# Routed expert blocks as plain fp32 products, with weights fetched per block by expert number

## The chip, the cores and the metric

One core of one Trainium2 chip runs the program. The metric is device time of one execution in microseconds (us), where less is better. A difference under about 1% is about what a measurement of this kernel cannot tell from no change.

## What is computed

The input is x [64, 5000]. The program makes 16 masked projections of it (1,024 tokens of width 128), adds an attention within groups of 16 tokens, and then a mixture of experts on the normed tokens `t`: two shared experts on every token, and two of eight routed experts for each token, weighted by the softmax of the router.

```python
h = tok(x, weight, bias, mask)              # [64, 16, 128]
h = h + attn(layernorm(h))
t = layernorm(h).reshape(1024, 128)
shared = sum(gelu(t @ sw1[n].T + sb1[n]) @ sw2[n].T for n in range(2)) + sb2.sum(0)
probs = softmax(t @ gate_w.T + gate_b); top_v, top_i = top_k(probs, 2)
cw = zeros_like(probs).at[rows, top_i].add(top_v)
oe = gelu(t @ rw1[e].T + rb1[e]) @ rw2[e].T + rb2[e]    # e = 0..7, hidden width 512
out = h + shared + einsum('etd,te->td', oe, cw)
```

## The kernel before

The work runs in stages. First 39 chunks of weights (1.12 MB each) stream in, VectorE masks them and TensorE multiplies (to about 114 us). Then comes the attention (to about 130 us), and then the mixture of experts, which is what the change touches. All orders are written out by hand, one program for each engine, with semaphores between them.

**Router.** TensorE transposes the normed tokens (`t_transposed(q)`, two halves, L915) and multiplies them with the first layer of shared expert 0 (`up(0)`, L981). `router_logits` (L998) makes the logits of all eight tiles, after which VectorE chooses two experts per token (`choose`, L722 to L734). TensorE counts places (L1006, L1008), VectorE works out where each of the 2,048 (token, expert) pairs goes (`assign`, L741 to L781), TensorE turns that into lists (L1016), and `addresses` (L786 to L792) writes the row numbers `src` and `dst`. Pairs are sorted by expert into NB = 23 blocks of 128 rows; a block has one expert. 

**Weights of the routed experts.** SyncE loads all eight experts at about 114 us (`w_raw`, 16 DMAs of 256 KB, L328) and the first-layer biases copied to all partitions (`bias_rows`, 2 MB, L330). fp32 values are split in two parts: ScalarE rounds to fp32r (`high_parts(e)`, L438), VectorE subtracts for the rest (`low_parts(e)`, L712). The 16 pieces of 128x512 of each engine stand between the router's steps in the two engines' programs. The products of a block are then made of fp32r parts: high times high, high times low, low times high.

**Blocks.** GpSimd gathers the token rows of a block from DRAM with an indirect DMA (`gather(b)`, L401, ten ahead) and scatters the results back (`scatter(b)`, L408). TensorE and VectorE first read the 23 expert numbers into registers (L1092, L842). For each block then:

- TensorE transposes the rows (`t_block`, L1053); ScalarE and VectorE split them (L535, L807).
- TensorE makes the first layer with the tokens as stationary operand, three products of 512 columns (`block_up`, L1063 to L1065), so the hidden values stand in rows: VectorE adds the bias (L814), ScalarE takes the gelu (L541), TensorE transposes four tiles (`block_turn`, L1072), ScalarE and VectorE split again (L547, L821).
- TensorE makes the second layer, eight products (`block_down`, L1086, L1087); VectorE adds its two halves into `y_rows` (`block_out`, L827).

The loop on TensorE takes `t_block(b+2)`, `block_up(b+1)`, `block_turn(b)` and `block_down(b-1)` in each turn. `last_up` (L1036) puts the four products of the last quarter of the shared first layer into turns 9, 12, 15 and 18.

**End.** The shared second layer (`down(k)`, L988) stands in columns. After the blocks TensorE turns it into rows and adds the second-layer biases (`base_turned(q)`, L1116 and L1117), and between the two halves it makes `down(LAST)`. SyncE waits for all scatters and loads the pairs (`y_in`, four DMAs of 256 KB, L340). VectorE adds base and residual (L863) and then both weighted pairs of every tile (16 instructions, L868); SyncE stores four pieces (L344).

## Time and profile before

| | us |
|---|---|
| median of 3 runs | 244.99 (244.18 to 245.68) |
| the profiled execution, its own time | 245.21 |
| its span, first to last instruction | 243.3 |
| TensorE busy (matmul) | 189.9 |
| VectorE busy | 180.2 |
| ScalarE busy | 69.7 |
| GpSimd busy | 58.5 |

The span is what the views of the trace count in; 1.91 us of the execution's time lie around it. Busy shares are means over stages with different limits, so the stage of the change is read by itself: TensorE's matmul busy time in it, what each engine waits for, and the order in which the engines hand on.

### The profile page before, as it was taken

The page shows a single profiled execution, that of the slowest core. Times are in us where ns is not written, and L with a number is a line of the kernel's source. Part 1 is how long each engine was busy: PE and PEld are TensorE (multiplying, and loading weights), DVE is VectorE, ACT ScalarE, POOL GpSimd, SP SyncE. Part 2 cuts the span into 40 slices and gives each one's busy share as a digit, 9 for nine tenths or more (in the row PEclk, how much of TensorE's full clock was granted, in tenths as well). Part 3 has the DMA queues.
Part 4 walks back from the last instruction along what each step waited for, and adds up shares of the span by engine and source line. Part 5 has one row for each costly group of instructions (what it writes and reads, how often), then busy time and mean ns, then how long its engine had stood idle before and what let it go on. Part 6 is the DMA issues. An engine that isn't in the chain of part 4 may idle for free.

```text
span 243.3 us, 3243 instructions
## 1 busy us (share of the span) xinstructions
PE 189.9 (78%) x957; PEld 101.3 (42%) x957; DVE 180.2 (74%) x289; ACT 69.7 (29%) x139; POOL 58.5 (24%) x76
## 2 busy tenths in 40 slices
PE   0499776677667766788897999729899999998950
PEld 0123211111111111123785644216798888886430
DVE  0897888788888888897798499925978777783126
ACT  2000000000000000001697968405556666650010
POOL 5050000000000000011030000674477777645000
PEclk9999999999999999999999999977999999999785
DMA  6999999999999999995998100011011122200502
GB/s 218 358 426 424 424 424 423 424 424 424 424 424 423 421 424 423 421 398 219 304 410 359 48 0 1 22 44 43 26 53 47 52 48 55 57 23 32 183 0 86
DMA packets 12830, 57.43 MB, mean 236 GB/s; under 512 B 2337, under 2 KB 3369, under 8 KB 7945
## 3 DMA queue, kind: packets, MB, share of 16 engines
q1 hardware_dynamic: 10898, 54.25, 55.3%
q0 software_dynamic: 1472, 3.02, 4.6%
q8 instruction: 6, 0.10, 0.2%
q10 hardware_dynamic: 448, 0.02, 0.1%
q14 instruction: 6, 0.05, 0.1%
HBM read 54.72 MB, written 2.56 MB: 235 GB/s over the span
## 4 chain that ended last, share of the span: by engine, by line
PE 40%; DMA 30%; DVE 21%; ACT 3%; issue 3%; DVEq 2%; SPq 0%; ACTq 0%
DMA ring<-tiles_dram 27%; PE psum L881 8%; DVE ring L284 7%; PE psum L1086 5%; PE psum L1072 4%; DVE w L712 3%; DMA rest_tile<-rest_dram 2%; PE psum L1063 2%; PE psum L988 2%; PE psum L1065 2%; PE psum L1064 2%; PE psum L1087 2%; DVEq L842 2%; PE psum L1117 1%; PE psum L1036 1%
## 5 line engine op out<-in xcount | busy, mean ns | idle before, releaser
L284 DVE TENSOR_TENSOR ring<-ring 128x2048 f32<-128x2048 f32 (+2 forms) x44 | 89.9, 2059 | 13.8 <-DMA ring<-tiles_dram 13.8
L881 PE MATMUL psum<-ring 128*64 128x512 f32 x312 | 77.2, 618 | 23.9 <-DVE ring L284 23.8
L881 PEld LDWEIGHTS psum<-ring 128*64 128x64 f32 x312 | 19.9, 139 | 81.9 <-DVE ring L284 55.6
L401 POOL DMA_INDIRECT t_rows<-t_dram,src x23 | 25.1, 1089 | 31.8 <-DVE dst L792 25.1
L441 ACT ACTIVATE h_rows<-psum 128x512 f32<-128x512 f32 x1 | 0.6, 597 | 109.5 <-PE psum L881 109.5
L408 POOL DMA_INDIRECT y_dram<-y_rows,dst x23 | 23.0, 998 | 17.2 <-DVE y_rows L827 12.9
L1086 PE MATMUL psum<-w,a_hi 128*128 x92 | 25.5, 354 | 1.7 <-DVE y_rows L827 1.7
L284 POOL TENSOR_TENSOR ring<-ring 128x512 f32<-128x512 f32 x1 | 1.7, 1719 | 92.3 <-DMA ring<-tiles_dram 92.3
L821 DVE TENSOR_TENSOR a_lo<-psum,a_hi 128x512 fp32r<-128x512 f32 x23 | 15.9, 692 | 7.4 <-ACT a_hi L547 7.3
L1087 PE MATMUL psum<-w,a_lo 128*128 x92 | 20.5, 223 | 0.0
L547 ACT ACTIVATE a_hi<-psum 128x512 fp32r<-128x512 f32 x23 | 13.8, 598 | 18.9 <-PE psum L1072 18.9
L1086 PEld LDWEIGHTS psum<-w,a_hi 128*128 128x128 f32 x92 | 17.3, 188 | 3.3 <-issue 3.1
L1087 PEld LDWEIGHTS psum<-w,a_lo 128*128 128x128 f32 x92 | 17.6, 191 | 1.0 <-issue 1.0
L814 DVE TENSOR_TENSOR g_pre<-psum,bias_rows 128x512 f32<-128x512 f32 x23 | 15.8, 687 | 1.8 <-PE psum L1065 0.9
L988 PE MATMUL psum<-act,sw 128*128 128x512 f32 x32 | 15.9, 650 | 0.0
L541 ACT ACTIVATE g<-g_pre 128x512 f32<-128x512 f32 x23 | 14.4, 626 | 2.8 <-DVE g_pre L814 2.8
L1072 PE MATMUL psum<-ident,g 128*128 128x128 f32 x92 | 14.4, 280 | 0.5 <-ACT g L541 0.4
L1072 PEld LDWEIGHTS psum<-ident,g 128*128 128x128 f32 x92 | 11.5, 143 | 4.3 <-ACT g L541 1.1
L1053 PE MATMUL psum<-ident,t_rows 128*128 128x128 f32 x23 | 6.9, 301 | 6.5 <-DVE tb_lo L807 4.0
L807 DVE TENSOR_TENSOR tb_lo<-psum,tb_hi 128x128 fp32r<-128x128 f32 x23 | 6.6, 287 | 7.0 <-issue 3.4
L981 PE MATMUL psum<-t_cols,sw 128*128 128x512 f32 x24 | 11.1, 599 | 0.8 <-ACT t_cols L503 0.8
L1063 PE MATMUL psum<-w,tb_hi 128*128 x23 | 11.6, 502 | 0.0
(158 smaller groups left out, 224.7 us busy)
## 6 DMA issues: line engine op xcount, KB each, us to landing
ring<-tiles_dram SPq DMA_DIRECT2D x37, 1120.0 KB, 11.8
w_raw<-experts_dram SPq DMA_DIRECT2D x16, 256.0 KB, 5.5
bias_rows<-routed_b_dram SPq DMA_DIRECT2D x1, 2048.0 KB, 11.5
sw<-experts_dram SPq DMA_DIRECT2D x2, 512.0 KB, 12.1
y_in<-y_dram SPq DMA_DIRECT2D x4, 256.0 KB, 3.6
ring<-tiles_dram SPq DMA_DIRECT2D x3, 256.0 KB, 10.7
ring<-tiles_dram SPq DMA_DIRECT2D x1, 608.0 KB, 10.7
ring<-tiles_dram SPq DMA_DIRECT2D x1, 512.0 KB, 11.6
```

Of the source, the lines that this page charges most:

```text
L284: return eng.tensor_tensor(w, w, m, ALU.mult)
L401: eng.indirect_dma_start(out=t_rows[:, b, :], out_offset=None, in_=t_dram[:, :], in_offset=bass.IndirectOffsetOnAxis(ap=src[:, b:b + 1].bi ...
L408: eng.indirect_dma_start(out=y_dram[:, :], out_offset=bass.IndirectOffsetOnAxis(ap=dst[:, b:b + 1].bitcast(U32), axis=0), in_=y_rows[:, b, ...
L541: eng.activation(g[:, b % 2, :], g_pre[:, b % 2, :], ACT.Gelu).then_inc(b_gelu, 1)
L814: eng.tensor_tensor(g_pre[:, b % 2, :], banks[b % 2][:, :], bias_rows[:, bass.ds(e, FF)], ALU.add).then_inc(b_biased, 1)
L821: eng.tensor_tensor(a_lo[:, b % 2, :], banks[2 + b % 2][:, :], a_hi[:, b % 2, :].bitcast(F32), ALU.subtract).then_inc(b_split, 1)
L881: return eng.matmul(banks[n // 2][el * B:(el + 1) * B, :], tile[0:parts, P:W0], tile[0:parts, c:c + 512], start=start, stop=stop)
L988: mm = eng.matmul(banks[4 + k % 2][:, :], sw[:, x, FF + fb * P:FF + (fb + 1) * P], act[:, k % 2, fb * HALF:(fb + 1) * HALF], start=x == 0 ...
L1063: eng.matmul(o, hi, w1[:, bass.ds(e, FF)], start=True, stop=False)
L1072: mm = eng.transpose(banks[2 + b % 2][:, fb * P:(fb + 1) * P], g[:, b % 2, fb * P:(fb + 1) * P], ident[:, :])
L1086: eng.matmul(bank[:, 0:2 * P], a_hi[:, b % 2, cols], both, start=fb == 0, stop=False)
L1087: mm = eng.matmul(bank[:, 0:P], a_lo[:, b % 2, cols], w2[:, bass.ds(e + fb * P, P)], start=False, stop=fb == FB - 1)
```

## The change

1. The fp32r splits go: `high_parts`, `low_parts`, `t_block_high`, `t_block_low`, `block_high`, `block_low`, `block_turn`, `block_bias`, `bias_rows` and the 16 early weight loads.
2. A block's first layer is four fp32 products with the weights as stationary operand and 128 tokens as moving one, so hidden values stand in columns; ScalarE takes the gelu of each 128x128 piece from PSUM with the bias as a per-partition operand (four instructions). The second layer is four fp32 products of 128 columns that give rows.
3. The weights of a block (512 KB) are loaded by SyncE into a ring of four, with the expert's number read into a register just before each load. A load into a place waits for `block_down` of the block four before. TensorE and VectorE read no registers.
4. The biases of all blocks come from one small product (`bias_of_blocks`).
5. The router's logits are made in two halves, the first ahead of `up(0)`; the shared products are cut into quarters and their order changes.
6. The shared second layer is made in rows (four quarters of 128 tokens, 16 products), with the biases as ten more rows (`last_biases`); quarters of it and the four last first-layer products stand in the turns of the block loop.
7. At the end VectorE adds the pairs of tiles 0 to 3 as before, while TensorE adds h and the pairs of tiles 4 to 7 with diagonal matrices of their weights (`diag`, made by ScalarE), and ScalarE copies and stores them. ScalarE's queue issues two of the four loads of pairs.
8. GpSimd keeps the two bounds of its indirect DMAs in registers set once.

```diff
-LAST_UP = (9, 12, 15, 18)
-CW_TURN = (5, 7)
+DOWN1_TURN, CW_TURN, DOWN2_TURN, BASE_TURN = (0, 1), (2, 3), (4, 5, 6, 7), 8
+LAST_UP = (9, 11, 13, 15)
+DIAG_TURN = (4, 5, 6, 7, 8, 10, 12, 14)
+WRING = 4
...
             eng.wait_ge(h_summed, 2)
-            for e in range(NR):
-                for part in range(2):
-                    eng.dma_start(weights_raw(part, e), experts[NS + e, :, part * FF:(part + 1) * FF])\
-                       .then_inc(w_loaded[e][part], 16)
...
+            eng.wait_ge(experts_known, 1)
+            for b in range(NB):
+                e = eng.value_load(e_at[0:1, b:b + 1], min_val=NS, max_val=NX - 1)
+                after(eng, b_down, b - WRING + 1)
+                eng.dma_start(w[:, b % WRING, :], experts[bass.ds(e, 1)].rearrange("a p c -> (a p) c"))\
+                   .then_inc(w_loaded[b % WRING], 16)
...
             def block_gelu(b):
...
+                for fb in range(FB):
+                    cols = slice(fb * P, (fb + 1) * P)
+                    n = eng.activation(g[:, b % 2, cols], banks[b % 2][:, cols], ACT.Gelu,
+                                       bias=block_b1[:, fb, b:b + 1])
...
+            eng.wait_ge(scattered, 16 * NB)
+            for n in (1, 3):
+                load_pairs(eng, n)
+            eng.wait_ge(base_done[1], 1)
+            eng.activation(out_sb[:, HT[1], :], tiled(banks[5][:, :]), ACT.Copy).then_inc(half_ready, 1)
...
+            def block_up(b):
+
+                after(eng, b_gelu, b - 1)
+                if b == 0:
+                    eng.wait_ge(gelu_done, FB * LAST)
+                eng.wait_ge(w_loaded[b % WRING], 16 * (b // WRING + 1))
+                eng.wait_ge(tb_copied, b + 1)
+                for fb in range(FB):
+                    mm = eng.matmul(banks[b % 2][:, fb * P:(fb + 1) * P], w[:, b % WRING, fb * P:(fb + 1) * P],
+                                    tb[:, b % 2, :], start=True, stop=True)
+                mm.then_inc(b_up, 1)
...
+                for fb in range(FB):
                     mm = eng.matmul(banks[6][:, 0:P], g[:, b % 2, fb * P:(fb + 1) * P],
+                                    w[:, b % WRING, FF + fb * P:FF + (fb + 1) * P], start=fb == 0, stop=fb == FB - 1)
                 mm.then_inc(b_down, 1)
...
+            for b in range(-2, NB):
+                if 0 <= b + 1 < NB:
+                    block_up(b + 1)
                 if b + 2 < NB:
                     t_block(b + 2)
+                if b in DOWN1_TURN:
+                    down(1, 2 + DOWN1_TURN.index(b))
                 if b in CW_TURN:
                     cw_turned(CW_TURN.index(b))
+                if b in DOWN2_TURN:
+                    down(2, DOWN2_TURN.index(b))
+                if b == BASE_TURN:
+                    last_biases(0, True).then_inc(base_done[0], 1)
                 if b in LAST_UP:
+                    up(LAST, LAST_UP.index(b))
+                if b >= 0:
+                    block_down(b)
...
+            for n in range(4):
+                down(LAST, n)
+            last_biases(1, False)
+            for n in range(4):
+                eng.matmul(banks[5][:, n * P:(n + 1) * P], ident[:, :], h2[:, 4 + n, :], start=False, stop=False)
+            eng.wait_ge(diag_ready, len(DIAG_TURN))
+            for piece in (1, 3):
+                eng.wait_ge(y_loaded[piece], 16)
+                for t in range(*OUT_PIECES[piece]):
+                    n = t - TILES // 2
+                    for k in range(TOPK):
+                        mm = eng.matmul(banks[5][:, n * P:(n + 1) * P], diag[:, k, n, :], y_in[:, TOPK * t + k, :],
+                                        start=False, stop=(t, k) == (TILES - 1, TOPK - 1))
```

How the order moves on the engines. TensorE around the router, before (L915 transposes the second half of the tokens, L981 is the shared first layer, L998 the logits, L1006 the first product of the places):

```order
L915 MATMUL psum<-ident,h_rows 128x128
L981 MATMUL psum<-t_cols,sw 128x512 x2
L998 MATMUL psum<-gate_w_sb,t_cols 128x8 [waits t_copied1,small_loaded0]
L998 MATMUL psum<-gate_w_sb,t_cols 128x8 x7
L981 MATMUL psum<-t_cols,sw 128x512 [waits gelu_done,t_copied1]
L981 MATMUL psum<-t_cols,sw 128x512 [waits gelu_done] x3
L1006 MATMUL psum<-sel,lower 128x72 [waits sel_ready]
```

and after (L859 is the transpose, L925 the shared first layer, L944 the logits):

```order
L944 MATMUL psum<-gate_w_sb,t_cols 128x8 [waits t_copied0,small_loaded0]
L944 MATMUL psum<-gate_w_sb,t_cols 128x8 x3
L925 MATMUL psum<-t_cols,sw 128x512 [waits sw_loaded0]
L859 MATMUL psum<-ident,h_rows 128x128 [waits t_ready1_12]
L859 MATMUL psum<-ident,h_rows 128x128
L859 MATMUL psum<-ident,h_rows 128x128 [waits t_ready1_34]
L859 MATMUL psum<-ident,h_rows 128x128
L925 MATMUL psum<-t_cols,sw 128x512
L944 MATMUL psum<-gate_w_sb,t_cols 128x8 [waits t_copied1,small_loaded0]
L944 MATMUL psum<-gate_w_sb,t_cols 128x8 x3
```

Behind the transposes of the second half stood two shared products and the logits of eight tiles; now one shared product and the logits of four tiles stand there.

TensorE in one turn of the block loop, before:

```order
L1053 MATMUL psum<-ident_86,t_rows_85 128x128 [waits tb_split,gathered9]
L1063 ISA [waits tb_split,b_biased]
L1063 MATMUL psum<-w1_51,tb_hi_81 128x512
L1064 ISA
L1064 MATMUL psum<-w1_51,tb_hi_81 128x512
L1065 MATMUL psum<-w1_51,tb_lo_82 128x512
L1072 MATMUL psum<-ident_86,g_84 128x128 [waits b_gelu,b_split]
L1072 MATMUL psum<-ident_86,g_84 128x128 x3
```

(then four times a pair of L1086 and L1087), and after, a turn without and the start of one with a shared product (L993 is the first layer, L983 the transpose, L1004 the second layer, L925 the shared product):

```order
L993 MATMUL psum<-tb_74,w_51 128x128 [waits tb_copied,w_loaded0,b_gelu]
L993 MATMUL psum<-tb_74,w_51 128x128 x3
L983 MATMUL psum<-ident_78,t_rows_77 128x128 [waits tb_copied,gathered13]
L925 MATMUL psum<-t_cols_73,sw_52 128x512 [waits cw_copied,gelu_done]
L1004 MATMUL psum<-w_51,g_76 128x128 [waits b_gelu,y_ready]
```

A block now has eight products and one transpose, and its first product waits for its weights.

SyncE before has the 16 loads behind one wait:

```order
L328 DMA w_raw<-experts_dram 128x512 [waits h_summed]
L328 DMA w_raw<-experts_dram 128x512 x15
L330 DMA bias_rows<-routed_b_dram 128x4096
L334 DMA t_dram<-h_rows 128x512 [waits t_ready0_34,t_ready0_12]
L334 DMA t_dram<-h_rows 128x512 [waits t_ready1_34,t_ready1_12]
```

and after (e_at holds the numbers; the second DMA is the next block's):

```order
L319 DMA t_dram<-h_rows 128x512 [waits t_ready1_34,t_ready1_12]
L325 TENSOR_LOAD e_at [waits experts_known,h_summed]
L325 ISA x2
L327 ISA
L327 DMA w<-experts_dram 128x1024
L325 TENSOR_LOAD e_at
L325 ISA x2
L327 ISA
L327 DMA w<-experts_dram 128x1024
```

The stores of the tokens come first now, and each of 23 loads has a register read of its own ahead of it.

## Rows read from the trace of the kernel before

**Rows 1.** Windows: us, busy (count) of PE, PEld, DVE, ACT, POOL; PEclk, DMA, GB/s.

```profile
163.50:224.00 60.50, 58.22 (x390) 49.30 (x390) 44.93 (x96) 34.35 (x75) 38.51 (x39) 0.97 0.17 43
226.00:227.00 1.00, 1.00 (x2) 0.50 (x2) 0.69 (x1) 0.00 (x0) 0.00 (x0) 0.50 0.00 0
```

**Rows 2.** Timeline of the router: start us, us, engine, line, operation.

```profile
136.43 1.85 PE L998 MATMUL psum<-gate_w_sb,t_cols 128*128 128x8 f32 x16
138.13 3.68 PE L981 MATMUL psum<-t_cols,sw 128*128 128x512 f32 x8
...
141.54 1.28 DVE L712 TENSOR_TENSOR w<-w_raw,w 128x512 fp32r<-128x512 f32 x2
...
142.75 0.16 DVE L741 TENSOR_SCALAR n_up<-psum 128x8 int32<-128x8 f32 x1
...
149.64 0.26 DVE L778 TENSOR_SCALAR e_at<-e_sum 128x24 int32<-128x24 f32 x2
...
150.02 1.29 DVE L712 TENSOR_TENSOR w<-w_raw,w 128x512 fp32r<-128x512 f32 x2
...
151.97 0.18 DVE L792 SCALAR_TENSOR_TENSOR dst<-ids,spare 128x24 int32<-128x24 f32 x1
152.07 2.49 DVE L712 TENSOR_TENSOR w<-w_raw,w 128x512 fp32r<-128x512 f32 x4
153.14 1.36 POOL L401 DMA_INDIRECT t_rows<-t_dram,src  x1 [25.09 <-DVE dst L792]
```

**Rows 3.** VectorE's register reads, L842: count, ns min/median/max, first and last start.

```profile
L842 DVEq FUSED_REGOPS  x23: 183/183/222, 155.8 to 162.3; - x23
...
L842 DVEq TENSOR_LOAD <-e_at x1: 2314/2314/2314, 153.5 to 153.5; - x1
```

**Rows 4.** Timeline of TensorE: the first block, and two in a row.

```profile
163.48 0.79 PE L1063 MATMUL psum<-w,tb_hi 128*128 x1
...
212.18 0.47 PE L1063 MATMUL psum<-w,tb_hi 128*128 x1
...
214.30 0.48 PE L1063 MATMUL psum<-w,tb_hi 128*128 x1
```

**Rows 5.** Timeline of the end, all engines.

```profile
222.87 0.42 DVE L827 TENSOR_REDUCE y_rows<-psum 128x128 f32<-128x256 f32 x1 [1.27 <-PE psum L1087]
...
224.07 0.97 POOL L408 DMA_INDIRECT y_dram<-y_rows,dst  x1 [0.73 <-DVE y_rows L827]
...
226.32 1.74 SPq L340 DMA_DIRECT2D y_in<-y_dram  x4
...
235.59 0.69 DVE L863 TENSOR_TENSOR base<-psum,h 128x512 f32<-128x512 f32 x1 [8.65 <-PE psum L1117]
...
237.61 3.90 SPq L344 DMA_DIRECT2D out_dram<-out_sb  x4
```

**Rows 6.** Timeline of TensorE: rates of fp32 products, two instructions each.

```profile
125.10 0.97 PEld L961 LDWEIGHTS psum<-hn,attn 128*128 128x128 f32 x8
...
222.62 0.30 PEld L1116 LDWEIGHTS psum<-ident,sh_cols 128*128 128x128 f32 x2
...
223.04 0.29 PEld L1117 LDWEIGHTS psum<-rb,cw_cols 8*128 8x128 f32 x2
```

**Rows 7.** ScalarE's copy of 128x128 out of PSUM, L535, ns min/median/max.

```profile
L535 ACT ACTIVATE tb_hi<-psum x23: 247/270/280, 159.3 to 214.7; 128x128 fp32r<-128x128 f32 x23
```

**Rows 8.** Timeline of GpSimd in the block loop.

```profile
200.67 1.03 POOL L401 DMA_INDIRECT t_rows<-t_dram,src  x1 [0.31 <-issue]
202.00 1.01 POOL L408 DMA_INDIRECT y_dram<-y_rows,dst  x1 [0.31 <-issue]
```

**Rows 9.** The weight loads, L328 (256 KB each, 16 in a row): issue to landing.

```profile
DMA to landing us min/median/max: 2.6/5.5/7.1
```

**Rows 10.** The gathers, L401: issue to landing.

```profile
DMA to landing us min/median/max: 2.5/2.8/3.9
```

**Rows 11.** The loads of pairs, L340 (256 KB each, four in a row): issue to landing.

```profile
DMA to landing us min/median/max: 3.2/3.6/3.9
```

More of the change, by code:

```diff
@@ L574, in _ @@
+            for b in range(-1, NB):
+                if b + 1 < NB:
                     block_gelu(b + 1)
-                if b == -1:
-                    shared_out(0)
                 if b in CW_TURN:
@@ L1091, in _ @@
[L1091 to L1094 removed]
+                    mm = eng.matmul(banks[6][:, 0:P], g[:, b % 2, fb * P:(fb + 1) * P],
+                                    w[:, b % WRING, FF + fb * P:FF + (fb + 1) * P], start=fb == 0, stop=fb == FB - 1)
```

403 lines of the change are left out of this document (161 added, 242 removed).

## The prediction

> **What bounds the kernel now.** I read the windows first, to see which engine fills the stretch that the change touches. From 163.50 to 224.00 TensorE is busy 58.22 of 60.50 us, at a mean granted clock of 0.97 [rows 1]: the block loop is TensorE's, and a block that carries nothing else takes 214.30 - 212.18 = 2.12 us [rows 4]. Next the timelines of the two ends of the loop, because there TensorE does not set the pace. Ahead of it, the router's chain hands on to the first gather at 153.14 [rows 2], but the first block's product starts at 163.48 only [rows 4]. What stands between is the reading of registers: VectorE's queue takes 2.31 us to load 23 numbers, and then 23 steps of 0.18 us, the last at 162.3 [rows 3]. Behind the loop, the last `y_rows` is written by 223.29 and the span ends at 243.3: 20.0 us, in which the loads of pairs start at 226.32 but VectorE's base is ready only at 235.59 + 0.69 = 236.28 [rows 5], since TensorE has turned both halves and made the last shared product.
>
> So there are three terms: when the first block starts, how long 23 blocks take, and what follows the last.
>
> **First term: the start, 163.5 to 153.7.** Both engines' register reads leave TensorE's and VectorE's queues, so the start falls back to whichever comes last of gather, weights and TensorE's own work.
>
> *Gather.* The logits: behind the second half's transposes one product of 512 columns less, 3.68 / 4 = 0.9 us at most (I take 0.85, as the row holds the last one's drain) [rows 2], and 8 of 16 instructions of logits less, half of 138.13 - 136.43 = 1.70, so 0.85 [rows 2]. That is 1.7 us. Between `choose` and `assign` the two L712 (141.54, 1.28 us) go; the places' products take their time instead, about 0.5 us of the 1.2 between them and 142.75, so 0.6 us are saved [rows 2]. Ahead of `addresses` the second pair of L712 (1.29 us) goes, and two small VectorE instructions of about 0.2 us are added where two of `g_sh` move away: 1.2 us saved [rows 2]. First gather at 153.14 - 1.7 - 0.6 - 1.2 = 149.6. It lands 2.5 to 3.9 us later [rows 10]; with 3.3 it is there at 152.9.
>
> *TensorE's own work.* The product of the lists ended about when L778 began, 149.64 [rows 2]; the first two of these savings, 2.3 us, bring it to 147.3. Behind it three shared products (2.6), four bias products (0.9) and eight quarter products (1.8, rate below) give 152.6. So the gather decides; then transpose 0.1, VectorE's copy and two hand-overs 0.6: first product at 153.7, 9.8 us earlier than 163.48.
>
> *Weights.* The expert numbers came at 149.64 + 0.26 [rows 2]; 2.3 us earlier and one small instruction later is 147.7. Then one register read, steps of 0.2 and an issue of 0.4 (1.74 / 4, rows 5), and a landing of 512 KB. The old loads of 256 KB landed in 2.6 to 7.1 us [rows 9]; the first is one that had the engines to itself, the last one with 15 others around it. Twice the bytes can cost nothing or double the 2.6, so 2.6 to 7.1 is the bound and 3.2 to 4 what I take, near the short end, since the DMA engines are only 0.17 busy in the loop [rows 1]. The first weights are there by 152.9: not late.
>
> **Second term: 23 blocks, 56.1 us instead of 59.8.** A fp32 product of 128x128 by 128 columns is two instructions, each with a weight load; eight loads take 0.97 us, of which the last is 0.19, so (0.97 - 0.19) / 7 = 0.111 a load and 0.223 a product [rows 6]. No row shows a run of such products that add up in one place, as the second layer has them. The cheap end is this 0.223; the dear end is the L1116 and L1117 rows, where a product of the same size starts 0.42 us after the last one, at full clock [rows 6]. I take 0.223: within each of those pairs the loads stand 0.11 apart too, and only from one line to the other, where the stationary operand has 8 rows instead of 128, is there a gap. Both layers of a block keep 128 rows.
>
> - 184 products x 0.223 = 41.0
> - 23 transposes x 0.11 = 2.5, eight of `cw` 0.9
> - six quarters of the shared second layer, 24 x 0.223 = 5.4
> - biases of one half, 4 x 0.223 plus 0.2 us for the change to ten rows and back = 1.3
> - four shared products of 512 columns at 0.86 = 3.4
> - waits: 0.6 at the start until the second block's copy, 0.5 at the end for the last gelu, 0.5 until `y_rows`
>
> The sum is 56.1, so the last `y_rows` stands at 153.7 + 56.1 = 209.8. A turn without extras lasts 1.9 us. What could be later than TensorE in a turn:
>
> *ScalarE* has four gelus per block. A 128x128 copy takes 0.27 us [rows 7]; with a bias I take 0.33, and no overlap gives 1.3 us. It has 0.11 + 0.89 + 0.89 + 0.11 = 2.0 us between the end of `block_up(b)` and the start of `block_down(b)`. Hidden, with 0.5 us to spare; the last shared gelus come in turns that TensorE's own extra product makes 0.86 us longer. *VectorE* has two copies of 128x128, under 0.7 us.
>
> *SyncE.* Per block: one register read, 0.2 us of steps [rows 3], an issue of 0.4 [rows 5], and it holds the next read until the wait for `b_down` is over. The row has one read of 23 numbers in 2.31 us [rows 3], so one number costs 0.10 us if the time goes by number and 2.31 if it is fixed. Neither end is excluded. Up to about 1.2 us the cycle of SyncE stays under 1.9 us and costs nothing; I take a value in that lower part, since VectorE's read waits in a busy queue and 23 numbers can't be free. The Trainium skill, "DMA: Bandwidth & Descriptors", section on latency and other measured facts, gives `tensor_load` a floor of about 600 ns; by it SyncE's cycle would be an estimated 1.2 us, and the sum stays. No row here shows a single read.
>
> *The ring.* The weights of block b are issued when `block_down(b-4)` ends and wanted two turns later, 3.8 us in the tightest turns (16 to 22). A landing of 3.2 just fits and one of 4 costs 0.1 us a turn, about 0.6 in all; I add 0.5 us for it.
>
> *GpSimd* issues 46 indirect DMAs, 1.0 us and a gap of 0.31 each [rows 8]: 60.3 us from 149.6, if it never waits. It would begin the last scatter at 208.6, 1.2 us ahead of the last `y_rows`, so it is the second bound. The bounds kept in registers can shorten its gap by a few hundredths or not; I leave 0.31. The first gather took 1.36 us beside VectorE's later L712 [rows 2], later ones 1.03 [rows 8]; with L712 gone I take 1.0. The Trainium skill ("SBUF — State Buffer", section "SBUF: two separate sides") says that GpSimd can't write its descriptors while VectorE holds the port they share. The 1.36 beside L712 agrees; by that page the copies of the loop, which read PSUM, would not hold it either, and the sum stays.
>
> *The clock.* The first L1063 takes 0.79 us, a later one 0.47 [rows 4]: after TensorE's wait for registers the clock was at its low level. Now the wait ahead of the first block is half a microsecond, so I cost the whole loop at full clock, 0.97 or better [rows 1].
>
> **Third term: after the last block, 12.6 us instead of 20.0.** From `y_rows` to the first load of pairs stay 226.32 - 223.29 = 3.0 us [rows 5]: 212.8. TensorE meanwhile makes 16 + 4 + 4 products, 5.6 us, ready at about 215, hidden behind the load. Two queues issue the four loads; each lands 3.2 to 3.9 us after its issue [rows 11], and the fourth, issued 1.3 us after the first before [rows 5], goes 0.4 to 0.8 earlier: the second pair is there 4.5 us after the first issue, 217.3. TensorE then has four products. The clock fell to 0.50 at 226 after just such bias products [rows 1], so I take 0.45 each, 1.8; ScalarE's copy and hand-overs 0.8; from the issue of a store to the end 243.3 - 241.1 = 2.2 [rows 5], and 0.3 for twice the size. 217.3 + 1.8 + 0.8 + 2.5 = 222.4. VectorE's half has eight instead of the 16 instructions that stood between 236.3 and 241.1, four of them behind the second pair: 1.2 us after 217.3, so it ends at 221.
>
> **The sum.** Span 222.4 + 0.5 for the ring = 222.9; with the 1.91 us around the span 224.8, and I say 225. Against the profiled execution's 245.21 that is -20.4: 9.8 from the start, 3.7 - 0.5 from the blocks, 7.4 from the end. The median of the runs, 244.99, is 0.2 us from the profiled execution's time, so the forecast stands for it too.
>
> **Rivals.**
>
> 1. *SyncE becomes the bound.* If a read costs 2.3 us whatever it reads, its cycle is 2.3 + 0.2 + 0.4 = 2.9 us; the 23rd load is issued at 147.7 + 23 x 2.9 = 214.4, lands at 218, and the last block still needs 4 us (two layers 1.8, gelus 1.3, hand-overs): `y_rows` at 222, so 222 + 12.6 + 1.9 = 237. For it: the only row is 2.31. Against it: that one brought 23 numbers.
> 2. *Weights land late.* At the median of the old loads, 5.5 us [rows 9], and 0.1 for the hand-over, a turn can't be under (5.5 + 0.1) / 2 = 2.8 us against a mean of 2.43: 19 turns x 0.37 = 7 us, so 232. For it: gathers and scatters share the engines. Against: the old loads queued behind each other, and these come one per turn, 0.5 MB in 2 us.
> 3. *GpSimd becomes the bound.* If issue and gap take 1.6 us beside the new traffic and VectorE's copies, 46 x 1.6 = 73.6 from 149.6: the last scatter ends at 223.2. The first load of pairs starts 226.32 - 225.04 = 1.3 us later [rows 5], 9.6 us follow (222.4 - 212.8) and 1.9 around the span: 236. For it: issues of 1.36 us were seen [rows 2]. Against: the later ones, 1.0 [rows 8].
> 4. *Slower: the products run one after the other with their weight loads.* In the block loop, if 128-column products that add into the same columns do not overlap, each takes 0.42 us [rows 6]. There are 240 of them (184 in blocks, 24 and 32 shared and last ones): 240 x 0.19 = 46 us more, 271. It decides from 20 / 240 = 0.08 us more per product, 0.31 us. For it: those rows are at full clock. Against it: the other row of the same size.
>
> **Chances.** Forecast 0.66 (220 to 230), rival 1 0.10, rival 2 0.12, rival 3 0.07, rival 4 0.04, and 0.01 for no change. The range 220 to 236 holds the first, rival 2, and about half of rivals 1 and 3; left out are rival 4 and the other halves. Faster by over 1%: 0.95; within 1% (what a measurement can't tell from no change): 0.01; slower: 0.04.
>
> **What would show it.** In the changed kernel's profile: first gather near 149.6 and first block product near 153.7 (later says the router's term is wrong); L993's weight loads 0.11 us apart; a bare turn of 1.9 us; SyncE's single read under 1.2 us; who ends TensorE's wait at L993 (DMA w: rival 2, or 1 if SyncE's queue is never idle); GpSimd's idle time before its last scatters, small but there (none: rival 3); the loads of pairs starting near 213 and the last product about 6 us later. Wrong altogether if the granted clock stays at half in the loop.

## The result

The changed kernel takes 236.09 us, the median of four runs (235.52 to 236.56), where the kernel before took 245.11 in the same session. The ratio is 0.963 (0.959 to 0.967): faster by 3.7%, where 8% was forecast. The profiled execution took 236.56 us with a span of 234.8. Some executions run slower at a lower clock whatever the kernel, so ratios leave out runs over 1.5% above the fastest of their kernel. The same kernel measured once more later gave 234.17 us and a ratio of 0.948 (0.941 to 0.955); its profile shows another moment at which the clock falls and other landings of the weights. So gains of a kernel are read from its trace first, and from ratios of several per cent only.

### The profile after

The router's chain and the first blocks, from the timeline of the changed kernel (start, duration, engine, line, and in brackets how long the engine had been idle and who ended it):

```profile
140.45 0.17 DVE L714 TENSOR_SCALAR n_up<-psum 128x8 int32<-128x8 f32 x1 [0.27 <-PE psum L955]
...
148.53 0.18 DVE L764 SCALAR_TENSOR_TENSOR dst<-ids,spare 128x24 int32<-128x24 f32 x1
148.78 3.65 SPq L327 DMA_DIRECT2D w<-experts_dram  x4
149.62 1.25 POOL L392 DMA_INDIRECT t_rows<-t_dram,src  x1 [21.39 <-DVE dst L764]
...
155.38 0.33 PE L983 MATMUL psum<-ident,t_rows 128*128 128x128 f32 x1 [2.45 <-DMA t_rows<-t_dram,src]
156.28 2.04 PE L993 MATMUL psum<-tb,w 128*128 128x128 f32 x8 [0.57 <-DVE tb L775]
...
159.01 2.04 PE L993 MATMUL psum<-tb,w 128*128 128x128 f32 x8 [0.48 <-DVE tb L775]
...
163.59 1.06 PE L993 MATMUL psum<-tb,w 128*128 128x128 f32 x8
```

The router's steps come 2.3 us earlier at L714 (142.75 in [rows 2]) and 3.4 us earlier at L764 (151.97 there). The first gather starts at 149.62, 3.5 us earlier than at 153.14 in [rows 2], and the first block's products at 156.28, 7.2 us earlier than the 163.48 of [rows 4]. But TensorE has waited 2.45 us for the first gather: it lands at 155.34, 5.7 us after its start, and four weight loads of 512 KB each are issued from 148.78 on, in the 3.65 us of the row of SyncE's queue. The first eight products take 2.04 us; those of the third block take 1.06. The windows say why:

```profile
core 0: us, PE busy (x) PEld busy (x) DVE busy (x) ACT busy (x) POOL busy (x), PEclk, DMA share, GB/s
155.00:156.00 1.00, 0.33 (x1) 0.14 (x1) 0.16 (x1) 0.00 (x0) 0.88 (x1) 0.88 1.01 320
156.00:162.00 6.00, 5.24 (x23) 4.90 (x24) 0.72 (x3) 2.05 (x8) 4.47 (x6) 0.50 0.41 145
162.00:184.00 22.00, 21.76 (x191) 21.26 (x191) 4.44 (x16) 10.46 (x36) 15.56 (x16) 0.99 0.70 210
184.00:221.60 37.60, 33.37 (x257) 29.89 (x257) 8.10 (x29) 19.30 (x64) 20.55 (x21) 1.00 0.68 206
```

Read the columns PEclk and DMA share. From 156 to 162 the granted clock is 0.50, the lower of the two levels, 1.2 GHz; the trace has it low from 155.8 to 162.6. From 184 on the clock is full, yet TensorE is idle 4.2 of 37.6 us; in [rows 1] it had been busy 58.22 of 60.50. And the DMA engines, 0.17 busy there, are now 0.7 busy from 162 to the end of the loop: the change reads weights only for blocks that run, but it reads them inside the loop.

The chain that ended last, from 199.4 to 212.2, one loose stretch and one tight one (start, duration, what the chain was in):

```profile
199.44 1.10 PE psum L993 x8
...
200.63 1.15 ACT g L517 x4
201.78 0.58 issue
202.37 1.13 PE psum L993 x8
...
205.80 1.14 PE psum L993 x8
...
208.19 1.13 PE psum L993 x8
209.32 0.11 PE psum L983
209.43 0.89 PE psum L1004 x8
210.32 0.89 PE psum L993 x8
211.21 0.11 PE psum L983
211.32 0.89 PE psum L1004 x8
```

At 209.32 the loop runs as it was drawn: transpose 0.11, second layer 0.89, first layer 0.89, a turn of 1.89 us. At 199.44, 202.37 and 205.80 it does not. There the first layer of a block waits for its weights, has nothing beside it when it runs, and the four gelus (1.15 us) behind it stand on the chain as well. The view doesn't name the weights: it calls the wait "issue", or puts it down to the gelus, which end last of what it follows. The landing times in the trace do. The load of block 16, issued at 196.86, landed at 202.28; the gelus had ended at 201.78, and the first layer started at 202.37. In blocks 12 to 22 nine of the eleven first layers start within 0.1 us of the landing of their weights. The register reads, the loads of weights (issue, then landing), the gathers and the loads of pairs:

```profile
L325 SPq TENSOR_LOAD <-e_at x23: 263/269/472, 147.8 to 210.9; - x23
...
L327 SPq DMA_DIRECT2D w<-experts_dram x23: 332/333/352, 148.8 to 212.4; - x23
...
DMA to landing us min/median/max: 3.5/5.0/6.4
...
DMA to landing us min/median/max: 2.7/4.9/6.0
...
DMA to landing us min/median/max: 3.4/4.0/4.6
```

A load of weights lands 5.0 us after its issue (line three; 512 KB), and it may not be issued before `b_down` of four blocks earlier, which is only two turns before its block's first layer. A single register read takes 0.27 us (line one). The gathers, 2.8 us in [rows 10], take 4.9 (line four).

The end, from the timeline:

```profile
221.33 0.29 DVE L780 COPY y_rows<-psum 128x128 f32<-128x128 f32 x1 [1.33 <-PE psum L1004]
...
224.99 0.81 SPq L291 DMA_DIRECT2D y_in<-y_dram  x2
225.00 0.86 ACTq L291 DMA_DIRECT2D y_in<-y_dram  x2
...
228.83 2.35 PE L1078 MATMUL psum<-y_in,diag 128*128 128x128 f32 x16 [1.79 <-DMA y_in<-y_dram]
```

From the last `y_rows` at 221.62 to the end at 234.8 there are 13.2 us, where [rows 5] had 20.0. So the change gained 7.2 us of the 9.8 forecast at the start and 6.8 of the 7.4 at the end; the loop, 59.8 us before (163.5 to 223.3), takes 65.3 (156.28 to 221.62), longer than before and 9.2 longer than forecast.

### The profile page after: what moved, and what is told of

Read it like the earlier page. It is cut to its first block, busy times and chain, and to the rows that moved or that the text cites. A ratio compares the mean times of both kernels' runs of the same rounds, so it can differ in the third digit from the quotient of the medians.

```text
span 234.8 us, 3171 instructions
## 1 busy us (share of the span) xinstructions
PE 185.9 (79%) x1092; PEld 111.0 (47%) x1092; DVE 137.2 (58%) x220; ACT 58.9 (25%) x153; POOL 54.3 (23%) x77
## 4 chain that ended last, share of the span: by engine, by line
PE 45%; DMA 33%; DVE 12%; ACT 3%; issue 3%; POOL 1%; SPq 0%; ACTq 0%; POOLq 0%; DVEq 0%
DMA ring<-tiles_dram 25%; PE psum L825 13%; PE psum L993 11%; PE psum L1004 7%; DVE ring L276 6%; PE psum L925 4%; DMA rest_tile<-rest_dram 3%; PE psum L933 3%; DMA t_rows<-t_dram,src 2%; ACT g L517 2%; DMA y_in<-y_dram 2%; PE psum L865 2%; PE psum L859 1%; DMA y_dram<-y_rows,dst 1%; PE psum L983 1%
## 5 line engine op out<-in xcount | busy, mean ns | idle before, releaser
L517 ACT ACTIVATE g<-psum,block_b 128x128 f32<-128x128 f32 x92 | 26.3, 368 | 36.3 <-PE psum L993 36.3
L993 PE MATMUL psum<-tb,w 128*128 128x128 f32 x184 | 27.0, 293 | 5.0 <-ACT g L517 2.4
L399 POOL DMA_INDIRECT y_dram<-y_rows,dst x23 | 23.0, 1000 | 19.8 <-DVE y_rows L780 18.6
L993 PEld LDWEIGHTS psum<-tb,w 128*128 128x128 f32 x184 | 23.9, 203 | 7.0 <-ACT g L517 3.4
L1004 PE MATMUL psum<-w,g 128*128 128x128 f32 x184 | 24.5, 276 | 0.5 <-ACT g L517 0.5
L1004 PEld LDWEIGHTS psum<-w,g 128*128 128x128 f32 x184 | 22.7, 192 | 2.7 <-issue 1.9
L933 PE MATMUL psum<-sw,act 128*128 128x128 f32 x128 | 16.5, 283 | 0.0
L933 PEld LDWEIGHTS psum<-sw,act 128*128 128x128 f32 x128 | 16.0, 201 | 1.0 <-issue 1.0
L925 PE MATMUL psum<-t_cols,sw 128*128 128x512 f32 x32 | 16.0, 606 | 0.0
L499 ACT ACTIVATE act<-psum,shared_b 128x512 f32<-128x512 f32 x12 | 8.2, 686 | 6.4 <-PE psum L925 6.4
L983 PE MATMUL psum<-ident,t_rows 128*128 128x128 f32 x23 | 6.6, 288 | 2.5 <-DMA t_rows<-t_dram,src 2.5
L865 PE MATMUL psum<-ident 128*128 128x128 f32 x60 | 7.7, 275 | 0.0
L865 PEld LDWEIGHTS psum<-ident 128*128 128x128 f32 x60 | 7.2, 192 | 0.0
## 6 DMA issues: line engine op xcount, KB each, us to landing
sw<-experts_dram SPq DMA_DIRECT2D x2, 512.0 KB, 12.1
```

Of the source, the lines that this page charges most:

```text
L399: eng.indirect_dma_start(out=y_dram[:, :], out_offset=bass.IndirectOffsetOnAxis(ap=dst[:, b:b + 1].bitcast(U32), axis=0), in_=y_rows[:, b, ...
L499: eng.activation(act[:, k % 2, fb * HALF:(fb + 1) * HALF], banks[fb][:, :], ACT.Gelu, bias=shared_b[:, c:c + 1]).then_inc(gelu_done, 1)
L517: n = eng.activation(g[:, b % 2, cols], banks[b % 2][:, cols], ACT.Gelu, bias=block_b1[:, fb, b:b + 1])
L865: eng.matmul(banks[bank][:, 0:P], ident[:, :], ident[:, :], start=True, stop=True)
L925: eng.matmul(bank[:, :], sw[:, x, fb * P:(fb + 1) * P], t_cols[:, cols], start=True, stop=True)\
L933: mm = eng.matmul(banks[4 + q][:, n * P:(n + 1) * P], act[:, q, fb * HALF + n * P:fb * HALF + (n + 1) * P], sw[:, x, FF + fb * P:FF + (fb ...
```

## The experiments

Four explanations stood at the outset. A: each load of 512 KB lands about 5 us after its issue, and a ring of four lets it be issued only two turns (3.8 us) ahead of use; with the crowd of the first four loads, which delays the first gather and so lets the clock fall, this is the whole 12 us. B: it is the chain of the four gelus, which also shows on the chain of waits. C: it is GpSimd's queue (the prediction's rival 3). D: the DMA engines are full, so that more loads in flight only land later. Unless said otherwise each kernel is the changed kernel with the one edit shown.

### A ring of eight

```diff
-WRING = 4
+WRING = 8
```

> Ring of eight places instead of four, nothing else. Theory A (a weight load lands 5.0 us after its issue at the median, but is wanted two bare turns, 3.8 us, after it, so turns wait for weights): the waits of TensorE at the first layer of blocks 12 to 22, about 6 us in all, go; time 236 - 6 = 230 us, bare turns 1.9 us to the end. Side effect under A: eight loads stand ahead of the first gather, which may land up to 2 us later. Rival B (the waits come from the four gelus of 1.15 us between the two layers, whatever the weights do): time stays 236 within 1 us. Rival C (DMA engines are full): landing grows with the depth, and the time stays.

Measured: 230.96 us (230.43 to 231.09), ratio 0.941 (0.937 to 0.945). The chain of waits in the same stretch of the loop:

```profile
205.18 0.89 PE psum L993 x8
206.07 0.11 PE psum L983
206.18 0.89 PE psum L1004 x8
207.07 0.89 PE psum L993 x8
```

Every turn is the tight one, 1.89 us (205.18 to 207.07), and the gelus are off the chain, with the same four gelus in each turn: B falls. GpSimd has the same 46 issues in a shorter loop: C falls. From the first product of block 12 to that of block 22 there are 21.54 us, against 26.86 in the changed kernel: 5.3 us. The loads of weights land neither sooner nor later (median 4.9 us), so D falls as well; they are only asked for sooner. The start gets worse, though, since eight loads now crowd it. From the same view of this kernel:

```profile
151.16 7.47 DMA t_rows<-t_dram,src
...
159.63 2.05 PE psum L993 x8
```

The second gather lands 7.47 us after its start (5.8 in the changed kernel), the second block starts at 159.63 instead of 159.01, and the clock is low from 157.3 to 164.1. The ring's worth is 5.3 us by the trace and, by its ratio of 0.941 against the changed kernel's two, 0.948 (below) and 0.963, 0.7 to 2.2 points.

### Idle products to keep the clock

Ten products of the identity are made ahead of the wait for the first gather.

```diff
-                eng.wait_ge(gathered[b], 16)
+                if b:
+                    eng.wait_ge(gathered[b], 16)
                 if b == 0:
                     eng.wait_ge(bias_copied, 1)
+                    for _ in range(10):
+                        eng.matmul(banks[7][:, 0:P], ident[:, :], ident[:, :], start=True, stop=True)
+                    eng.wait_ge(gathered[b], 16)
```

> Ten products of 128 columns on a constant, written to a place nobody reads, stand ahead of TensorE's wait for the first gather. Theory: the clock falls to its low level at 155.9 because TensorE waits 2.5 us for the gather, and costs 3 us until 162.4; with the products it stays high, the first layer of blocks 0 and 1 takes 0.9 us each instead of 2.0; time 236 - 3 = 233 us at most, less if the weight ring gives part of it back. Rival: the clock falls anyway from the gaps between blocks 0 and 1; time stays.

Measured: 229.44, 230.15, 231.98 and 235.93 us; the first three give a ratio of 0.940 (0.932 to 0.947). The profile is that of the 235.93 run:

```profile
157.98 0.33 PE L987 MATMUL psum<-ident,t_rows 128*128 128x128 f32 x1 [0.91 <-DMA t_rows<-t_dram,src]
```

In it the first block ran at full clock (1.13 us for its eight products, from 155.94 on), but then TensorE waited 0.91 us for the second gather, and the clock fell at about 158.8 all the same. The mean granted clocks of the four runs, in the order above, are 1.00, 0.997, 0.993 and 0.985, and those of the changed kernel's first four 0.981 to 0.985: in the shorter runs the clock was down for less time or not at all. They lie 4.1 to 6.6 us under that kernel's first median, more than the 2.7 us that the clock cost in its trace. They have no profile, so where the rest came from is not known.

### Weights paced by the gathers

```diff
                 after(eng, b_down, b - WRING + 1)
+                if b >= 2:
+                    eng.wait_ge(gathered[b - 2], 16)
```

> From the third on, each weight load also waits for the gather of the block two before it, so only two loads stand beside the first gather. Theory (the first gather lands 5.7 us after its start because 2 MB of weights share the DMA engines with it, 0.9 busy): it lands after about 4 us, the first block starts 1.5 us earlier, and TensorE's wait is short enough that the clock may stay high: 231 to 235 us. Rival (a gather into rows at that moment takes 5.7 us by itself): first block at 156.3 as before, 236 us.

Measured: 232.13 us (231.07 to 232.43), ratio 0.946 (0.940 to 0.950), span 230.5. With two loads instead of four ahead of it, the first gather lands 4.5 us after its start instead of 5.7, and the first product starts at 155.34, 0.9 us sooner. The weights land in a median of 4.6 us instead of 5.0. The clock still fell, for less time (0.50 from 155.7 to 159.2): the third block starts 5.9 us after the first, against 7.31. The crowd of loads is a cause of the late gather, then, but the forecast's 3.3 us is out of reach even with two.

### All three together

```diff
-WRING = 4
+WRING = 8
...
+                if b >= 2:
+                    eng.wait_ge(gathered[b - 2], 16)
...
+                    for _ in range(10):
+                        eng.matmul(banks[7][:, 0:P], ident[:, :], ident[:, :], start=True, stop=True)
```

> The three edits together: ring of eight, paced loads, products ahead of the first block. If the three losses (weights late 6 us, clock 3 us, first gather 1.5 us) are separate and complete, 236 - 10.5 = 225.5 us, which is what was forecast; if one bound hides behind another, GpSimd's 46 issues of 1.31 us from 149.6 hold the last scatter to 209.9 and the time to 224 at least.

Measured: 226.01 us (225.9 to 227.43), ratio 0.923 (0.918 to 0.928), span 224.3. Windows of this kernel, columns as above:

```profile
156.00:184.00 28.00, 27.53 (x238) 26.38 (x238) 5.83 (x20) 14.46 (x50) 21.43 (x22) 1.00 0.92 309
184.00:212.20 28.20, 27.71 (x231) 26.11 (x230) 7.27 (x26) 17.28 (x57) 19.06 (x19) 1.00 0.60 172
```

and the first blocks in its timeline:

```profile
155.75 1.13 PE L999 MATMUL psum<-tb,w 128*128 128x128 f32 x8 [0.57 <-DVE tb L777]
...
157.47 1.13 PE L999 MATMUL psum<-tb,w 128*128 128x128 f32 x8 [0.47 <-DVE tb L777]
...
160.33 1.06 PE L999 MATMUL psum<-tb,w 128*128 128x128 f32 x8
```

The clock is 1.00 over the whole loop and TensorE is idle 1.0 us of 56.2. The loop takes 56.4 us, from 155.75 to 212.19; 56.1 had been forecast. The third block starts 4.58 us after the first, not 7.31. The weights still land 5.2 us after their issue: it is hidden, not gone. The time is the forecast's to a microsecond, but in part by luck. The loop, its waits and its clock are now as forecast; the first product still comes 2.0 us late (the first gather lands in 4.2 us, not 3.3), and the end took 12.1 us where 12.6, and 0.5 for the ring, were forecast.

### Half the bytes

Each block loads 256 KB, and the second layer multiplies by the tile of the first; the weights of the second layer are left out.

```diff
-                eng.dma_start(w[:, b % WRING, :], experts[bass.ds(e, 1)].rearrange("a p c -> (a p) c"))\
+                eng.dma_start(w[:, b % WRING, 0:FF], experts[bass.ds(e, 1), :, 0:FF].rearrange("a p c -> (a p) c"))\
...
-                                    w[:, b % WRING, FF + fb * P:FF + (fb + 1) * P], start=fb == 0, stop=fb == FB - 1)
+                                    w[:, b % WRING, fb * P:(fb + 1) * P], start=fb == 0, stop=fb == FB - 1)
```

> The changed kernel with 256 KB a block: only the first-layer weights are loaded, and the second layer multiplies by the same tile (its results are meaningless, its instructions as many and as long). Theory A (5.0 us to landing is mostly bytes on shared DMA engines): landing falls to about 3.5 us, the waits of blocks 12 to 22 go as with the ring of eight, and the first gather lands about 2 us earlier; 228 to 230 us. Rival B (it is a fixed delay of the queue behind gathers and scatters): landing stays at 4.5 us or more and the time at 234 us or more.

Measured: 227.01 us (226.23 to 227.51), ratio 0.920 (0.914 to 0.926), with the ring still of four and no idle products. The loads of weights, issue to landing, and the first transpose and the first three blocks in the timeline:

```profile
DMA to landing us min/median/max: 2.5/2.9/4.1
...
153.31 0.33 PE L983 MATMUL psum<-ident,t_rows 128*128 128x128 f32 x1 [0.45 <-DMA t_rows<-t_dram,src]
...
154.21 1.13 PE L993 MATMUL psum<-tb,w 128*128 128x128 f32 x8 [0.57 <-DVE tb L775]
...
155.92 2.00 PE L993 MATMUL psum<-tb,w 128*128 128x128 f32 x8 [0.47 <-DVE tb L775]
...
160.41 1.06 PE L993 MATMUL psum<-tb,w 128*128 128x128 f32 x8
```

The landing falls from 5.0 to 2.9 us with the bytes, and the first gather is there at 153.3: one cause, the megabytes in flight, does both. The landing of 3.2 to 4 that the forecast took is that of a load of 512 KB with little beside it: the changed kernel's first, issued at 148.78, landed in 3.6 us.

The rows show one thing more. TensorE's wait for the first gather is 0.45 us here, the half microsecond of the forecast, and the clock fell all the same (0.50 from 156.0 to 159.4): the second block's products take 2.00 us, and the third block starts 6.20 us after the first, against 4.58 in the kernel before this one.

### Fewer gathers

Only the first ten blocks gather their rows; blocks 10 to 22 turn the rows of an earlier block again, and the other 13 gathers are left out.

```diff
-                if b + AHEAD < NB:
+                if b + AHEAD < 10:
                     gather(b + AHEAD)
...
-                eng.wait_ge(gathered[b], 16)
+                if b < 10:
+                    eng.wait_ge(gathered[b], 16)
...
-                eng.transpose(banks[7][:, 0:P], t_rows[:, b, :], ident[:, :]).then_inc(tb_turned, 1)
+                eng.transpose(banks[7][:, 0:P], t_rows[:, b % 10, :], ident[:, :]).then_inc(tb_turned, 1)
```

> The changed kernel with only the first ten gathers; blocks 10 to 22 read the rows of blocks 0 to 9 and 0 to 2 again (results meaningless, TensorE's work the same). Theory A (landing of 5.0 us comes from the weights' own bytes and from the ring's rhythm): landings stay near 5.0 and the waits in turns 12 to 22 stay, 236 us within 1. Rival B (gathers on the same DMA engines delay the weights): landings in blocks 0 to 12 fall by 1 us or more and the time by 2 us or more. GpSimd's load halves in both.

Measured: 232.59 us (231.16 to 235.92), ratio 0.941 (0.932 to 0.951). The weights land in a median of 4.6 us instead of 5.0, and from block 12 to block 22 there are 24.5 us, against 26.9 and 25.5 in the changed kernel's two profiles. That is neither of the two outcomes written down. The interval overlaps that of the changed kernel's second measurement (0.941 to 0.955), so the time decides nothing. By the landings the gathers have a small share, about 0.4 us beside the 2.1 us of the second 256 KB, and even that is not certain: the paced kernel showed 4.6 us with all its gathers.

### The pairs on one engine

VectorE adds all 16 tiles' pairs, SyncE issues all loads and stores, and the products of `diag` and of `h2` go.

```diff
-            for n in (0, 2):
+            for n in range(4):
                 load_pairs(eng, n)
...
-            eng.wait_ge(scattered, 16 * NB)
-            for n in (1, 3):
-                load_pairs(eng, n)
-            eng.wait_ge(base_done[1], 1)
-            eng.activation(out_sb[:, HT[1], :], tiled(banks[5][:, :]), ACT.Copy).then_inc(half_ready, 1)
...
-            for n in (0, 2):
+            for n in (0, 2, 1, 3):
                 t0, t1 = OUT_PIECES[n]
...
-            last_biases(1, False)
+            last_biases(1, True).then_inc(base_done[1], 1)
```

> The changed kernel with one part undone: VectorE adds all 16 weighted pairs and both bases, SyncE's queue issues all four loads of pairs and all stores; TensorE makes no products with h and the diagonals. Theory A (the 7 us gained behind the last block come from having the base ready before the pairs land, the second engine is worth little): VectorE needs 16 x 0.31 = 4.9 us from the first landing instead of 2.5, so it ends 1 to 2 us later than the changed kernel, 237 to 238 us. Rival B (the split over two engines carries the gain): 5 us or more, over 241 us.

Measured: 235.76, 236.56, 231.13 and 236.8 us. The times can't be used for a difference this small, but the trace can. Its end in the timeline:

```profile
223.36 1.76 SPq L291 DMA_DIRECT2D y_in<-y_dram  x4
...
231.10 0.61 DVE L807 SCALAR_TENSOR_TENSOR out_sb<-y_in,cw,base 128x128 f32<-128x128 f32 x2
```

From its last `y_rows` (219.98 + 0.29) to the end of the span (234.0) are 13.7 us, against 13.2 in the changed kernel. That 0.5 us is no measure of the second engine yet: the unedited end took 12.1 to 13.3 us in the profiles of nine other kernels here, and 14.6 in the changed kernel's second profile, where the clock was at 0.50. What the trace does rule out is rival B, 5 us or more. Most of the 6.8 us by which the changed kernel's end is shorter came with what stood behind `y_rows` before and no longer does: the turned halves and the last shared product that the base waited for [rows 5].

### Useful products in place of idle ones

The kernel with all three edits, but `down(1, 2)` and `down(1, 3)`, which stood in the turns of blocks 0 and 1, are made ahead of the loop and fill TensorE's wait for the gather; two idle products stay.

```diff
-DOWN1_TURN, CW_TURN, DOWN2_TURN, BASE_TURN = (0, 1), (2, 3), (4, 5, 6, 7), 8
+CW_TURN, DOWN2_TURN, BASE_TURN = (2, 3), (4, 5, 6, 7), 8
...
-                    for _ in range(10):
+                    for _ in range(2):
...
-            down(1, 0)
-            down(1, 1)
+            for n in range(4):
+                down(1, n)
...
-                if b in DOWN1_TURN:
-                    down(1, 2 + DOWN1_TURN.index(b))
```

> Ring of eight and paced loads as before, but instead of ten products nobody reads, the last two quarters of the shared second layer (eight products) stand in TensorE's wait for the first gather, with two idle products behind them, and leave turns 0 and 1. Theory (the loop is TensorE's alone once the weights come in time, so work moved out of it into the wait is gained whole): 226.0 - 8 x 0.223 = 224.2 us. Rival (GpSimd's 46 issues hold the last scatter to 149.9 + 60.3 = 210.2): at least 223.0, so less than 1.8 us is gained, and its idle time before the last scatters goes to nothing.

Measured: 224.66 us (224.04 to 225.38, six runs), ratio 0.909 (0.903 to 0.914), span 223.6. The loop takes 54.7 us, 1.8 less than with ten idle products (56.4), which is the price of the eight products moved, 8 x 0.223. This version is 9.1% below the kernel before, where the change alone gave 3.7 to 5.2%.

### That version without pacing

```diff
-                if b >= 2:
-                    eng.wait_ge(gathered[b - 2], 16)
```

> The best version so far (ring of eight, two quarters of the shared second layer in TensorE's wait for the first gather) without the pacing of the weight loads. Theory (the early weight loads only delay the first gathers): gathers 0 to 2 land 1 to 3 us later, the loop starts later by as much, and TensorE may fall to the low clock: 226 to 229 us. Rival (eight places make the loads' order irrelevant): 224.7 us.

Measured: 226.04 us (225.55 to 228.96), ratio 0.915 (0.907 to 0.924). The second gather lands at 158.3 and TensorE waits 1.13 us for it; the clock stays at 1.00 through the loop. The pacing is worth about 1.4 us by the medians, though the intervals overlap, and in the traces the last `y_rows` stands 1.7 us later without it (212.1 against 210.4).

### That version with the logits late

The first term rests on the logits of each half coming behind that half's own transposes; here they come behind all of `up(0)` again.

```diff
             t_transposed(0)
-            router_logits(0)
+            eng.wait_ge(t_copied[0], 1)
             up(0, 0)
-            t_transposed(1)
             up(0, 1)
-            router_logits(1)
+            t_transposed(1)
             for fb in (2, 3):
                 up(0, fb)
+            router_logits(0)
+            router_logits(1)
```

> The best version so far with one part of the change undone: the logits of all eight tiles stand behind the whole of the first shared product again. Theory (first term of the prediction): the choice of experts and so the first gather come 1.7 us later, at 151.5, and the end with it: 224.7 + 1.7 = 226.4 us. Rival (TensorE's own work sets the start, since it is filled until 155 now): no change.

Measured: 226.45 us (225.99 to 227.0), ratio 0.919 (0.913 to 0.926), 1.8 us above the version it is made from; 1.7 was the forecast's price. In the traces the gather, and with it the last `y_rows`, moves by 1.56. The first gather, in the timeline of this kernel and then of the one it is made from:

```profile
151.08 1.25 POOL L394 DMA_INDIRECT t_rows<-t_dram,src  x1 [22.89 <-DVE dst L766]
```

```profile
149.52 1.25 POOL L394 DMA_INDIRECT t_rows<-t_dram,src  x1 [21.36 <-DVE dst L766]
```

### The changed kernel once more

No edit; on the chip of the last group of runs, to learn how far its own time varies.

> The changed kernel once more, beside the two others on one chip: 236 us if the clock falls at the start of the loop as it did in its four runs; theory says that a run in which it does not fall would be about 3 us shorter.

Measured: 234.17 us (232.94 to 235.7), ratio 0.948 (0.941 to 0.955), span 233.9. The clock fell at 157.6, so that the first block ran at full clock and the second at 0.50, and from block 12 to block 22 there are 25.5 us where the first profile had 26.9. Behind the last `y_rows` there are 14.6 us instead of 13.2, with the clock at 0.50 from 225.9 on. The mechanism is the same, and its price varies by a microsecond or two.

## Why the forecast was wrong where it was

The direction was right and the time too short by 11.1 us (225 against 236.1), 11.9 in spans (222.9 against 234.8). By the forecast's own steps:

| step | forecast | measured |
| --- | --- | --- |
| first gather starts | 149.6 | 149.62 |
| first gather's landing | 3.3 | 5.7 |
| first block's product | 153.7 | 156.28 |
| a bare turn | 1.9 | 1.89 |
| single register read | under 1.2 | 0.27 |
| weights' landing | 3.2 to 4 | 5.0 (the first, 3.6) |
| clock in the loop | 0.97 or better | 0.50 from 155.8 to 162.6, then 1.00 |
| loop, to the last `y_rows` | 56.1 + 0.5 | 65.3 |
| behind it | 12.6 | 13.2 |

**The step that failed** is the one under *Weights*: "3.2 to 4 what I take, near the short end, since the DMA engines are only 0.17 busy in the loop". The 0.17 was measured with the weights' bytes outside the loop. The change puts 23 loads of 512 KB into it, and from 162 on the share is 0.7. The estimate took an occupancy from before and did not add to it the traffic that the change itself brings. Rival 2 had the mechanism and nearly the number (5.5 against 5.0 us), and the bound (2.6 to 7.1) held it. Its price of 7 us was close as well: 0.8 and 5.3 us of waits in the turns 2 to 12 and 12 to 22. It had spread them evenly over 19 turns, but they stand where the turns are barest. Its total of 232 was short because the start, below, was missing from it. Halving the bytes, and a longer ring, each remove those waits.

**The same cause, at the start.** The gather was costed at 3.3 us, from [rows 10], where no loads of weights stood beside it. It took 5.7, which moved the first product by 2.6 us (2.4 for the landing, 0.1 in the steps behind it). And the wait of 2.45 us that this gave TensorE undid "I cost the whole loop at full clock". The clock fell, and the first two turns cost 2.7 us more than at full clock: the third block starts 7.31 us after the first (156.28 to 163.59), against 4.58 in the kernel with all three edits (155.75 to 160.33). The forecast saw that a wait ahead of the first block sets its clock, but had put that wait at half a microsecond, out of the same 3.3. Its step from there to full clock was weak by itself: with half the bytes the wait was 0.45 us, and the low clock still cost 1.6 us (6.20 against 4.58).

**The third term** was 0.6 us short, less than the 1.2 us by which the same end varies between kernels (12.1 to 13.3). The loads of pairs were issued 3.4 us after `y_rows`, not 3.0, and landed in 4.0, not 3.2 to 3.9; against that the products of the second half ran at full clock (16 in 2.35 us, with the wait for the second load among them), not at 0.45 each.

The account is: 2.6 for the start, 2.7 for the clock, 0.8 + 5.3 for the weights and 0.6 for the end, less the 0.5 that the forecast had set aside for the ring. That is 11.5 of 11.9 us. The other 0.4 lies in the sum for the loop itself: with no waits for weights and at full clock it took 56.4 us, not 56.1.

**What held.** The fp32 product of 0.223 us in both layers, which the forecast chose between two rows 0.2 us apart, holds: two tight layers take 0.89 us each, so rival 4 is out. The router's savings came out to 0.02 us, closer than their parts: the logits, tried alone, are worth 1.56 us and not 1.7. ScalarE's gelus take 0.368 us each and, since they overlap, 1.15 us for four, under the 1.3 that was hidden. Rival 1 is out: 0.27 us for a read of one number. The Trainium skill, "DMA: Bandwidth & Descriptors", section on latency and other measured facts, has a floor of about 600 ns for `tensor_load`. The measurement goes against it: the 23 reads on SyncE have a median of 269 ns, and even the longest takes 472. Rival 3 is out as well: GpSimd was idle 18.6 us of the loop, waiting for `y_rows`:

```profile
202.14 0.99 POOL L399 DMA_INDIRECT y_dram<-y_rows,dst  x1 [1.08 <-DVE y_rows L780]
...
205.96 0.98 POOL L399 DMA_INDIRECT y_dram<-y_rows,dst  x1 [2.83 <-DVE y_rows L780]
```

The gap between two of its DMAs is still 0.31 us, so the bounds kept in registers bought nothing. One small step failed without consequence: the first gather, taken as 1.0 us with L712 gone, still takes 1.25, beside VectorE instructions of 0.17 to 0.23 us each. So at most 0.11 of the 1.36 in [rows 2] was L712's doing, and the 1.36 is no sign that GpSimd waited for it.

**Left open.** The waits for weights vary by one to two microseconds between executions, and no run tells why. The three short runs with idle products gained up to 3.9 us more than the clock explains. What makes the clock fall at the start of the loop in one kernel and not in another is not known; the waits ahead of it are listed below. How much of the 5.0 us the gathers account for is known only as small.

## What to carry to other kernels

When a change moves a transfer into a stretch, the occupancy read from the old trace is the wrong one: add the new bytes, and cost the neighbours' landings (here a small gather on which everything waits) by it as well. A ring must be as long as landing over turn plus two (a ring of four gave a lead of only two turns), here 5.0 / 1.9 + 2 = 4.6, so five at the least by this estimate, and six by the longest landing, 6.4 us (eight was tried, five and six were not); and the first fill of a longer ring should be paced behind the small loads that start the work. Where an engine must wait ahead of its busiest stretch, give it useful work from inside that stretch: eight products moved there, with two idle ones, made the kernel 1.4 us faster than ten idle ones alone.

## What the runs showed of the hardware

- A load of 512 KB in this loop lands in 5.0 us at the median and 3.5 at the shortest, one of 256 KB in 2.9 and 2.5. The second half adds 1.0 us at best and 2.1 in the loop, where the DMA engines are 0.7 busy on average.
- The first gather, 64 KB, landed in 3.0 us before the change, in 3.7 beside four loads of 256 KB, in 4.2 to 4.6 beside two of 512 KB, and in 5.2 to 5.8 where four or eight are issued in a row. The second gather took 5.7 to 6.9 us beside four such loads and 7.3 to 7.5 beside eight.
- TensorE's clock fell to its lower level (0.50, 1.2 GHz) after a wait of 2.45 us that had followed a busy stretch, and was back only at 162.6. With the ring of eight and a wait of 2.48 us it fell only after the first block, at 157.3. In the profile with idle products it fell behind a wait of 0.91 us, and with half the bytes behind one of 0.45; in that of the best version without pacing it stayed at 1.00 behind one of 1.13 us. The length of the last wait alone doesn't tell.
- A register read of one number takes 0.27 us on SyncE, where one of 23 numbers took 2.31 on VectorE [rows 3]: by these two rows the time goes by number, at roughly 0.1 us each.
